# A gated recurrence on eight cores: the product of gate and candidate moved ahead of the scan that splits the state

## The chip, the cores and the metric

The kernel runs on the 8 cores of one Trainium2 chip. Every core runs the same program on 16 of the 128 sequences, and no core talks to another. The metric is the device time of the slowest core in microseconds (us), as the median of several runs.

## The reference, cut to what matters

```python
vz = video @ C_z + b_z
vr = video @ C_r + b_r
vh = video @ C + b
xz = jnp.einsum('btd,de->bte', seq, W_z)
xr = jnp.einsum('btd,de->bte', seq, W_r)
xh = jnp.einsum('btd,de->bte', seq, W)

def step(h, xs):
    xzt, xrt, xht = xs
    z = jax.nn.sigmoid(xzt + h @ U_z + vz)
    r = jax.nn.sigmoid(xrt + h @ U_r + vr)
    hh = jnp.tanh(xht + r * h @ U + vh)
    h_new = (1.0 - z) * h + z * hh
    return (h_new, h_new)
...
x = x + _L0_cond_ref(cond_1024, x, ...)
```

The sequences have 64 steps and 256 features, the state has 256 as well. All is float32; the result is the input plus the state after each step.

## The kernel before, in words

The 256 features lie as 2 halves of 128 partitions, so the state of a core's 16 sequences is a tile of 128 x 32 numbers. The 64 steps are cut into 4 chunks of 16. For each chunk and gate (R, Z, H) a PSUM bank `pre` gathers the gate's sum: the constant part `v`, the projection of `x` (made ahead for a whole chunk by TensorE, in float32 pieces that fill the steps of the chunk before), and in each step the product of the state with `U`.

TensorE multiplies in float16 pieces. The state (scaled by 4096) is split into a high part `h_hi` and a low part `h_lo`, each a float16 tile, and `U` into `u_hi` and `u_lo`. The high part comes from a guess: `hh_guess` and `r_guess` are gates computed from the high parts alone, which lets TensorE start its products with `h_hi` before the exact tanh `hh` is there. Only the short products with the low part wait for the exact value.

One step t of VectorE (DVE) runs so: `rh` = h * r with the exact r, `minus_s` = (z-1) * h, `rh_lo` = rh - `rh_hi` (line 690 and 700); then `q_guess` = z * `hh_guess` and `h_hi` = `q_guess` - `minus_s`, and `s_less_hi` = s - `h_hi` with s = -`minus_s`. In the trace `h_hi` and `rh_hi` are written to the tile `frames`, `s_less_hi` and the exact `hh` to the tile `terms`, z in the scale of the state to the tile `factors`. A scan over pairs (line 760) then multiplies and adds: from `terms` = (hh, s_less_hi) and `factors` = (0, z) it makes z * hh + s_less_hi, which is the low part of the new state; it is written to the tile `row`. `q` = z * hh, `rh_hi` for the next step from `r_guess`, and the whole new state `h_all` = `q` - `minus_s` follow, and the output `y_sb` = state + x (line 710).

Engines meet by semaphores. An instruction of DVE carries one wait; a second wait is an instruction of its own, which stands ahead of it (in the code a `wait_ge` above another one). `h_made` counts `h_hi`, `s_less_hi`, `q` and `h_all`; `hh_ready` counts the exact tanh of ACT (line 605); `h_lo_ready` counts the scan and is what TensorE waits for before its products `pre<-row` (lines 355 and 376), after which ACT makes the exact `r` (line 582, tile `r_ps`).

Two further kinds of DVE work are spread over the steps by hand. Outputs: one for each step behind `h_all`, none in `BLOCK_STEPS` (the next output then covers two steps), and in two halves around a step boundary for those of `HALVED_BEFORE`, the second half between `q_guess` and `h_hi`. The low parts of `x` for the third and fourth chunk (`x_lo`, line 718), in the steps of `X_LO_PIECES`, also between `q_guess` and `h_hi`; those of the second chunk are made ahead of step 0. `DONE` says which output completes which step, and the stores on SP's queue go by it.

Of the kernel before, what the change touches and what calls it, by code (L numbers as in the profile page):

```python
# [23 lines left out]
ALU = mybir.AluOpType  # L24
# [12 lines left out]
CHUNK = 16  # L37

GROUP = 4
# [26 lines left out]

def gated_recurrence(nc, x, small, u_all, w_all, c_all, out):
    CHUNKS, _, _, _, B = x.shape
    T, E = CHUNKS * CHUNK, NC * P
    assert CHUNK * NC * B * 4 == 2048 and u_all.shape == (3, P, NC, E)  # L70

    with ExitStack() as ctx:
        def sb(name, shape, dt=F32):
            return ctx.enter_context(nc.sbuf_tensor(name, shape, dt))
# [4 lines left out]
        def sem(name):  # L79
            return ctx.enter_context(nc.semaphore(name))  # L80
# [37 lines left out]
        z_state, hh, s_less_hi = factors[:, :, :, 1], terms[:, :, :, 0], terms[:, :, :, 1]  # L118
# [4 lines left out]
        q, q_guess = sb("q", [P, NC, B]), sb("q_guess", [P, NC, B])  # L123
# [47 lines left out]
        def chunk_sums(c, g, m):  # L171
            return pre[c % 2][g][:, :, m]
# [53 lines left out]
        h_made, h_lo_ready = sem("h_made"), sem("h_lo_ready")  # L226
# [4 lines left out]
        def hh_guess_count(t):  # L231
            return 2 * t + 1
# [7 lines left out]
        def q_guess_count(t):  # L240
            return 2 * t

        def h_hi_count(t):
            return 4 * t - 1 if t else 1

        def s_less_hi_count(t):
            return 4 * t

        def q_count(t):
            return 4 * t + 1  # L250

        def h_count(t):
            return 4 * t + 2

        def part_count(c):

            return c + 1 if c < 2 else 2 * c

        x_plus_s_ready = sem("x_plus_s_ready")
        y_ready = sem("y_ready")  # L260
# [8 lines left out]

        BLOCK_STEPS = range(2, T, 10)
        X_LO_PIECES = {}
        x_steps = iter(range(2 * CHUNK, T))
        for t in (*range(6, 12), *range(14, 22), 24, 25, *range(26, 32), *range(34, 42)):
            start = next(x_steps)
            X_LO_PIECES[t] = (start, 2 if t in (26, 27) else 1)
            if t in (26, 27):
                next(x_steps)
        HALVED_BEFORE = {2, 4, 5, *range(44, 52), *range(54, 62)}  # L280
        X_LO_COUNTS = (1, CHUNK // GROUP) + tuple(sum(start // CHUNK == c for start, _ in X_LO_PIECES.values())
                                                  for c in (2, 3))

        DONE = [1]
        for t in range(1, T - 1):
            if t in HALVED_BEFORE:
                DONE.append(t)
            if t not in BLOCK_STEPS and t + 1 not in HALVED_BEFORE:
                DONE.append(t + 1)
        DONE += [T - 1, T]  # L290

        PRODUCTS = [(g, m, part, k) for g, part in
                    ((H, HI_HI), (H, LO_HI), (R, HI_HI), (R, LO_HI), (Z, HI_HI), (Z, LO_HI),
# [56 lines left out]
        def _(pe):  # L350
# [39 lines left out]
            def project(c, products):  # L390

                mm = None
                for g, m, part, k in products:
                    weights, moving = ((w_hi, x_hi), (w_lo, x_hi), (w_hi, x_lo))[part]
                    if m == 0 and k == 0:
# [9 lines left out]
                        elif part == HI_LO and (g == R or c == 0):  # L405

                            pe.wait_ge(x_lo_ready[c], X_LO_COUNTS[c])
                    mm = nc.tensor.matmul(chunk_sums(c, g, m), weights[:, g, k, m * P:(m + 1) * P],  # L408
# [217 lines left out]
        def _(dve):  # L626
# [62 lines left out]
            def combine(place, a, b, op, scale=1.0):  # L689
                return nc.vector.scalar_tensor_tensor(out=place, in0=a, scalar=scale, in1=b, op0=ALU.mult, op1=op)  # L690

            def rh_low_and_minus_s(t):
                h_old = h_all[:, t - 1]
                dve.wait_ge(r_ready, t)
                if t == 1 or t - 1 in BLOCK_STEPS:

                    dve.wait_ge(h_made, h_count(t - 1))
                combine(rh[:], h_old, r, ALU.mult).then_inc(rh_made, 1)
                dve.wait_ge(gates_ready, z_count(t))
                nc.vector.scalar_tensor_tensor(out=minus_s[:], in0=z[:], scalar=1.0, in1=h_old, op0=ALU.subtract,  # L700
                                               op1=ALU.mult).then_inc(s_made, 1)
                dve.wait_ge(rh_made, rh_count(t))
                combine(rh_lo[:], rh[:], rh_hi[:], ALU.subtract).then_inc(rh_lo_ready, 1)

            def z_times(place, of_hh):
                return combine(place, z[:], of_hh, ALU.mult, scale=STATE)

            def result(y, h, x, scale=1.0 / STATE):

                return nc.vector.scalar_tensor_tensor(out=y, in0=h, scalar=scale, in1=x, op0=ALU.mult,  # L710
                                                      op1=ALU.add)

            def output(steps, halves=slice(0, NC)):
                return result(y_sb[:, steps, halves], h_all[:, steps, halves], x_sb[:, steps, halves])

            def low_of_x(start, n):
                part = slice(start, start + n)
                nc.vector.tensor_tensor(x_lo[:, part], x_sb[:, part], x_hi[:, part].bitcast(F32),
                                        ALU.subtract).then_inc(x_lo_ready[start // CHUNK], 1)

            dve.wait_ge(x_hi_ready, part_count(1))
            for start in range(CHUNK, 2 * CHUNK, GROUP):
                low_of_x(start, GROUP)

            dve.wait_ge(gates_ready, z_count(0))
            dve.wait_ge(hh_ready, 1)
# [9 lines left out]
            pending = 0  # L736
            for t in range(1, T - 1):
                rh_low_and_minus_s(t)
                dve.wait_ge(gates_ready, hh_guess_count(t))
                z_times(q_guess[:], hh_guess[:]).then_inc(s_made, 1)  # L740

                if t == 1:
                    output(slice(0, 1)).then_inc(y_ready, 1)
                    pending = 1
                if t in HALVED_BEFORE:
                    output(slice(pending, t), slice(1, NC)).then_inc(y_ready, 1)
                    pending = t
                if t in X_LO_PIECES:
                    if X_LO_PIECES[t][0] % CHUNK == 0:
                        dve.wait_ge(x_hi_ready, part_count(X_LO_PIECES[t][0] // CHUNK))  # L750
                    low_of_x(*X_LO_PIECES[t])

                dve.wait_ge(s_made, q_guess_count(t))
                combine(h_hi[:], q_guess[:], minus_s[:], ALU.subtract).then_inc(h_made, 1)
                dve.wait_ge(h_made, h_hi_count(t))
                combine(s_less_hi, minus_s[:], h_hi[:], ALU.subtract, scale=-1.0).then_inc(h_made, 1)

                dve.wait_ge(hh_ready, t + 1)
                dve.wait_ge(h_made, s_less_hi_count(t))
                nc.vector.tensor_tensor_scan(scanned.rearrange("p kb two -> p (kb two)"),  # L760
                                             factors[:].rearrange("p k b two -> p (k b two)"),
                                             terms[:].rearrange("p k b two -> p (k b two)"),
                                             0.0, ALU.mult, ALU.add).then_inc(h_lo_ready, 1)
                combine(q[:], z_state, hh, ALU.mult).then_inc(h_made, 1)
                dve.wait_ge(r_guess_ready, t)
                combine(rh_hi[:], r_guess[:], h_hi[:], ALU.mult).then_inc(rh_made, 1)
                dve.wait_ge(h_made, q_count(t))
                combine(h_all[:, t], q[:], minus_s[:], ALU.subtract).then_inc(h_made, 1)

                if t not in BLOCK_STEPS:  # L770
                    dve.wait_ge(h_made, h_count(t))
                    if t + 1 in HALVED_BEFORE:
                        output(slice(pending, t + 1), slice(0, 1))
                    else:
                        output(slice(pending, t + 1)).then_inc(y_ready, 1)
                        pending = t + 1

            t = T - 1
            rh_low_and_minus_s(t)
            output(slice(pending, t)).then_inc(y_ready, 1)  # L780
            dve.wait_ge(s_made, q_guess_count(t - 1) + 1)
            result(x_plus_s[:], minus_s[:], x_sb[:, t], -1.0 / STATE).then_inc(x_plus_s_ready, 1)
            dve.wait_ge(hh_ready, T)
# [40 lines left out]
```

## Time and profile before

| | |
|---|---|
| median of 3 runs | 147.5 us (147.07 to 149.18) |
| profiled execution | 147.87 us |
| its span, first to last instruction of the slowest core | 146.1 us |
| spans of the 8 cores | 143.5 to 146.1 us |
| busy TensorE, VectorE, ScalarE | 131.2, 117.9, 78.3 us |

The profiled execution is one run: its instructions give the rows below, its time is 1.8 us more than its span. Busy time is the sum of recorded durations; recorded matmuls overlap each other, and so do VectorE's instructions, so a busy share is not a share of a limit.

### The profile page before, as it was taken

Reading aid. Unit: us, or ns where it says so; the run is one execution under the profiler, and the core shown is the slowest. Engines: PE = TensorE matmul, PEld = TensorE weight load, DVE = VectorE, ACT = ScalarE, POOL = GpSimd, SP = SyncE. Lnnn points to the kernel's source line nnn. Section 1 sums busy time; section 2 is a strip of 40 time slices with the busy share of each in tenths; the row PEclk is TensorE's granted clock in tenths of the full one; section 3 lists DMA queues with packets and bytes.
Section 4 is the critical chain, followed back from the end, with each engine's and each line's share of the span. In section 5 each row is a group of like instructions: output and inputs, shape, how many; then the busy total and the mean of one; then the engine's idle time right before and its main releaser. Section 6 shows DMA issues by size and latency. Waiting matters only on the chain.

```text
span 146.1 us, 7311 instructions; the slowest of 8 cores (143.5 to 146.1 us)
## 1 busy us (share of the span) xinstructions
PE 131.2 (90%) x2967; PEld 109.3 (75%) x2967; DVE 117.9 (81%) x761; ACT 78.3 (54%) x437; POOL 3.6 (2%) x9
## 2 busy tenths in 40 slices
PE   7749999999999989999999899999999888888882
PEld 2349898888888778888788778788888666677661
DVE  0544857888898999888998889888888898888883
ACT  3013935565465566665655666754556464645451
POOL 2005200000000000000000000000000000000000
PEclk9975589999999999999999999999999999999999
DMA  4898000000000020000000010000000100000000
GB/s 134 201 289 282 33 0 4 7 2 4 4 0 7 4 76 0 4 2 7 4 4 0 31 52 4 0 4 7 2 4 4 72 4 2 4 4 4 32 29 20
DMA packets 2914, 4.94 MB, mean 34 GB/s; under 512 B 704, under 2 KB 832, under 8 KB 2880
## 3 DMA queue, kind: packets, MB, share of 16 engines
q1 hardware_dynamic: 2880, 4.48, 10.2%
q8 instruction: 23, 0.38, 1.1%
q14 instruction: 11, 0.09, 0.2%
HBM read 3.43 MB, written 1.05 MB: 31 GB/s over the span
## 4 chain that ended last, share of the span: by engine, by line
PE 52%; DVE 31%; ACT 5%; DMA 5%; issue 4%; SPq 1%; DVEq 0%
PE pre L363 16%; PE pre L355 11%; PE pre L408 9%; PE r_ps L386 7%; DVE rh L690 6%; DVE frames L690 5%; ACT r_ps L582 5%; DMA c_raw<-c 5%; DVE minus_s L700 4%; DVE rh_lo L690 4%; DVE q_guess L690 3%; PE pre L419 3%; PE hh_ps L427 2%; DVE y_sb L710 2%; DVE row L760 2%
## 5 line engine op out<-in xcount | busy, mean ns | idle before, releaser
L363 PE MATMUL pre<-frames,u_hi 128*128 128x48 f16 x756 | 45.2, 183 | 0.0
L363 PE MATMUL pre<-frames,u_lo 128*128 128x48 f16 x756 | 45.1, 183 | 0.0
L363 PEld LDWEIGHTS pre<-frames,u_hi 128*128 128x128 f16 x756 | 32.4, 96 | 0.0
L363 PEld LDWEIGHTS pre<-frames,u_lo 128*128 128x128 f16 x756 | 32.4, 96 | 0.0
L605 ACT ACTIVATE terms<-pre 128x32 f32<-128x32 f32 x64 | 12.9, 202 | 24.8 <-PE pre L355 23.6
L760 DVE TENSOR_TENSOR_SCAN row<-factors,terms 128x64 f16<-128x64 f32 x62 | 18.1, 291 | 6.4
L355 PEld LDWEIGHTS pre<-rh_lo,u_hi 128*128 128x128 f16 x252 | 10.4, 96 | 14.9 <-DVE rh_lo L690 13.2
L582 ACT ACTIVATE r_ps<-pre 128x32 f32<-128x32 f32 x63 | 11.5, 182 | 18.7 <-PE pre L355 16.6
L355 PE MATMUL pre<-rh_lo,u_hi 128*128 128x16 f16 x252 | 16.3, 173 | 5.4 <-DVE rh_lo L690 5.4
L386 PE MATMUL r_ps<-frames,u_hi 128*128 128x48 f16 x248 | 16.6, 185 | 2.9 <-DVE frames L690 1.4
L612 ACT ACTIVATE r_guess<-r_ps 128x32 f32<-128x32 f32 x62 | 12.3, 198 | 10.0 <-PE r_ps L386 3.9
L386 PEld LDWEIGHTS r_ps<-frames,u_hi 128*128 128x128 f16 x248 | 10.5, 96 | 8.7 <-DVE frames L690 3.4
L355 PE MATMUL pre<-row,u_hi 128*128 128x16 f16 x252 | 16.3, 173 | 0.0
L386 PE MATMUL hh_ps<-frames,u_hi 128*128 128x48 f16 x248 | 16.0, 183 | 0.2 <-DVE frames L690 0.2
L710 DVE SCALAR_TENSOR_TENSOR y_sb<-h_all,x_sb 128x32 f32<-128x32 f32 (+2 forms) x76 | 14.0, 185 | 1.9
L376 PE MATMUL pre<-row,u_hi 128*128 128x48 f16 (+1 forms) x252 | 15.4, 179 | 0.0
L690 DVE SCALAR_TENSOR_TENSOR rh<-h_all,r_ps 128x32 f32<-128x32 f32 x63 | 11.9, 189 | 3.1 <-ACT r_ps L582 1.7
L594 ACT ACTIVATE factors<-z 128x32 f32<-128x32 f32 x62 | 14.2, 229 | 0.0
L690 DVE SCALAR_TENSOR_TENSOR terms<-minus_s,frames 128x32 f32<-128x32 f32 x62 | 12.0, 194 | 2.1
L408 PE MATMUL pre<-x_hi,w_hi 128*128 128x256 f32 x48 | 12.9, 346 | 0.0
L585 ACT ACTIVATE z<-pre 128x32 f32<-128x32 f32 x64 | 12.7, 198 | 0.4 <-PE pre L408 0.2
L419 PE MATMUL pre<-const-float32-0.0 128*128 128x512 f16 x29 | 12.0, 500 | 0.8 <-PEq L816 0.8
(65 smaller groups left out, 234.4 us busy)
## 6 DMA issues: line engine op xcount, KB each, us to landing
x_sb<-x_t SPq DMA_DIRECT2D x4, 256.0 KB, 8.9
u_raw<-u SPq DMA_DIRECT2D x3, 256.0 KB, 3.3
c_raw<-c SPq DMA_DIRECT2D x3, 256.0 KB, 6.9
w_raw<-w SPq DMA_DIRECT2D x3, 256.0 KB, 8.8
out<-y_sb SPq DMA_DIRECT2D x3, 256.0 KB, 2.0
out<-y_sb SPq DMA_DIRECT2D x1, 192.0 KB, 1.9
out<-y_sb SPq DMA_DIRECT2D x1, 48.0 KB, 1.6
small_sb<-small SPq DMA_DIRECT2D x1, 19.0 KB, 6.0
```

Source lines behind the costliest of these rows:

```text
L355: mm = nc.tensor.matmul(sums(t, g)[:, m], weights[:, g, k, m * P:(m + 1) * P], moving[:, k], start=False, stop=last and k == NC - 1, skip_ ...
L363: mm = nc.tensor.matmul(out_wide, weights[:, g, k, m * P:(m + 1) * P], framed[name][:, k, part], start=False, stop=False, skip_group_check ...
L376: mm = nc.tensor.matmul(bank[:, at - before:at + B + behind], u_hi[:, g, k, m * P:(m + 1) * P], h_lo_row[:, start - before:start + B + beh ...
L386: mm = nc.tensor.matmul(out_wide, u_hi[:, g, k, m * P:(m + 1) * P], framed[name][:, k, part], start=False, stop=False, skip_group_check=True)
L408: mm = nc.tensor.matmul(chunk_sums(c, g, m), weights[:, g, k, m * P:(m + 1) * P], chunk_of(moving, c)[:, :, k], start=False, stop=False, s ...
L419: return nc.tensor.matmul(bank[:], zero.to_broadcast([P, P]), zero.to_broadcast([P, 512]), start=True, stop=True)
L582: nc.scalar.activation(r, sums(t, R), ACT.Sigmoid, scale=back_r).then_inc(r_ready, 1)
L594: nc.scalar.activation(z_state, z[:], ACT.Copy, scale=STATE).then_inc(z_state_ready, 1)
L605: nc.scalar.activation(hh, sums(t, H), ACT.Tanh, scale=back_h).then_inc(hh_ready, 1)
L690: return nc.vector.scalar_tensor_tensor(out=place, in0=a, scalar=scale, in1=b, op0=ALU.mult, op1=op)
L710: return nc.vector.scalar_tensor_tensor(out=y, in0=h, scalar=scale, in1=x, op0=ALU.mult, op1=ALU.add)
L760: nc.vector.tensor_tensor_scan(scanned.rearrange("p kb two -> p (kb two)"), factors[:].rearrange("p k b two -> p (k b two)"), terms[:].rea ...
```

## The change

In each of the 62 steps the instruction for `q` moves from behind the scan to ahead of it. The wait for the exact tanh now stands ahead of `q`, the wait for `s_less_hi` ahead of the scan. The scan reads the tanh as well; it comes behind `q` on the same engine. The lists that spread outputs and low parts of `x` are changed too: `BLOCK_STEPS` every 11 steps in place of 10, other steps and more double pieces in `X_LO_PIECES`, fewer steps in `HALVED_BEFORE`, six pieces in place of four for the second chunk, and the output of step 62 is made in step 62 and no longer in step 63.

```diff
-        BLOCK_STEPS = range(2, T, 10)
+        BLOCK_STEPS = range(2, T, 11)
...
-        for t in (*range(6, 12), *range(14, 22), 24, 25, *range(26, 32), *range(34, 42)):
+        for t in (*range(6, 13), *range(15, 22), *range(26, 33), *range(36, 41)):
             start = next(x_steps)
-            X_LO_PIECES[t] = (start, 2 if t in (26, 27) else 1)
-            if t in (26, 27):
+            X_LO_PIECES[t] = (start, 2 if t in (6, 7, *range(26, 30)) else 1)
+            if t in (6, 7, *range(26, 30)):
                 next(x_steps)
-        HALVED_BEFORE = {2, 4, 5, *range(44, 52), *range(54, 62)}
-        X_LO_COUNTS = (1, CHUNK // GROUP) + tuple(sum(start // CHUNK == c for start, _ in X_LO_PIECES.values())
+        HALVED_BEFORE = {2, 43, 44, *range(48, 55)}
+        X_LO_COUNTS = (1, 6) + tuple(sum(start // CHUNK == c for start, _ in X_LO_PIECES.values())
...
-        DONE += [T - 1, T]
+        DONE.append(T)
...
-            for start in range(CHUNK, 2 * CHUNK, GROUP):
-                low_of_x(start, GROUP)
+            for start, n in ((0, 4), (4, 4), (8, 2), (10, 2), (12, 2), (14, 2)):
+                low_of_x(CHUNK + start, n)
...
                 dve.wait_ge(hh_ready, t + 1)
+                combine(q[:], z_state, hh, ALU.mult).then_inc(h_made, 1)
                 dve.wait_ge(h_made, s_less_hi_count(t))
                 nc.vector.tensor_tensor_scan(scanned.rearrange("p kb two -> p (kb two)"),
                                              factors[:].rearrange("p k b two -> p (k b two)"),
                                              terms[:].rearrange("p k b two -> p (k b two)"),
                                              0.0, ALU.mult, ALU.add).then_inc(h_lo_ready, 1)
-                combine(q[:], z_state, hh, ALU.mult).then_inc(h_made, 1)
                 dve.wait_ge(r_guess_ready, t)
...
             rh_low_and_minus_s(t)
-            output(slice(pending, t)).then_inc(y_ready, 1)
             dve.wait_ge(s_made, q_guess_count(t - 1) + 1)
```

## Rows read from the trace of the kernel before

**Rows 1.** The page, part 1: busy us (share of the span), instructions.
```profile
PE 131.2 (90%) x2967; PEld 109.3 (75%) x2967; DVE 117.9 (81%) x761; ACT 78.3 (54%) x437; POOL 3.6 (2%) x9
```
**Rows 2.** Busy time by stretch: stretch, its length, engines, granted clock, DMA.
```profile
24.06:62.72 38.66, 37.10 (x935) 31.49 (x932) 34.34 (x236) 22.99 (x137) 0.00 (x0) 1.00 0.03 10
62.72:101.38 38.66, 37.25 (x933) 31.49 (x929) 34.33 (x235) 23.53 (x139) 0.00 (x0) 1.00 0.03 11
101.38:141.97 40.59, 35.62 (x956) 29.42 (x953) 35.73 (x245) 21.97 (x136) 0.00 (x0) 1.00 0.05 15
```
**Rows 3.** The scan's line: duration in ns, min/median/max, first and last start.
```profile
L760 DVE TENSOR_TENSOR_SCAN row<-factors,terms x62: 291/291/292, 24.1 to 142.0; 128x64 f16<-128x64 f32 x62
```
**Rows 4.** Timeline of DVE in one step: start us, us, instruction.
```profile
80.97 0.19 DVE L690 SCALAR_TENSOR_TENSOR rh<-h_all,r_ps 128x32 f32<-128x32 f32 x1
...
81.20 0.19 DVE L690 SCALAR_TENSOR_TENSOR rh_lo<-rh,frames 128x32 f16<-128x32 f32 x1
81.31 0.18 DVE L690 SCALAR_TENSOR_TENSOR q_guess<-z,hh_guess 128x32 f32<-128x32 f32 x1
81.41 0.18 DVE L718 TENSOR_TENSOR x_lo<-x_sb,x_hi 128x32 fp32r<-128x32 f32 x1
81.53 0.19 DVE L690 SCALAR_TENSOR_TENSOR frames<-q_guess,minus_s 128x32 f16<-128x32 f32 x1
81.75 0.19 DVE L690 SCALAR_TENSOR_TENSOR terms<-minus_s,frames 128x32 f32<-128x32 f32 x1
82.05 0.29 DVE L760 TENSOR_TENSOR_SCAN row<-factors,terms 128x64 f16<-128x64 f32 x1
82.26 0.17 DVE L690 SCALAR_TENSOR_TENSOR q<-factors,terms 128x32 f32<-128x32 f32 x1
82.34 0.18 DVE L690 SCALAR_TENSOR_TENSOR frames<-r_guess,frames 128x32 f16<-128x32 f32 x1
82.45 0.19 DVE L690 SCALAR_TENSOR_TENSOR h_all<-q,minus_s 128x32 f32<-128x32 f32 x1
82.68 0.19 DVE L710 SCALAR_TENSOR_TENSOR y_sb<-h_all,x_sb 128x32 f32<-128x32 f32 x1
82.90 0.19 DVE L690 SCALAR_TENSOR_TENSOR rh<-h_all,r_ps 128x32 f32<-128x32 f32 x1
```
**Rows 5.** Timeline of ACT in the same step; in brackets idle time before and its releaser.
```profile
81.74 0.21 ACT L605 ACTIVATE terms<-pre 128x32 f32<-128x32 f32 x1 [0.39 <-PE pre L355]
82.08 0.20 ACT L612 ACTIVATE r_guess<-r_ps 128x32 f32<-128x32 f32 x1
...
82.69 0.18 ACT L582 ACTIVATE r_ps<-pre 128x32 f32<-128x32 f32 x1
```
**Rows 6.** Timeline of PE in the same step; four matmuls are merged in a row.
```profile
82.09 0.26 PE L363 MATMUL pre<-frames,u_hi 128*128 128x48 f16 x4
82.19 0.26 PE L363 MATMUL pre<-frames,u_lo 128*128 128x48 f16 x4
82.39 0.26 PE L355 MATMUL pre<-row,u_hi 128*128 128x16 f16 x4
```
**Rows 7.** The chain that ended last, at the first scan: start us, us, what.
```profile
23.76 0.20 DVE terms L690
...
23.99 0.02 DVEq L759
...
24.06 0.29 DVE row L760
```
**Rows 8.** Timeline of DVE: a double piece of `x_lo` and what follows.
```profile
73.67 0.22 DVE L718 TENSOR_TENSOR x_lo<-x_sb,x_hi 128x64 fp32r<-128x64 f32 x1
73.81 0.18 DVE L690 SCALAR_TENSOR_TENSOR frames<-q_guess,minus_s 128x32 f16<-128x32 f32 x1
```
**Rows 9.** Timeline of DVE ahead of the loop: the first high part of the state.
```profile
20.78 0.19 DVE L690 SCALAR_TENSOR_TENSOR frames<-z,terms 128x32 f16<-128x32 f32 x1 [0.49 <-ACT terms L605]
```
**Rows 10.** Timeline of DVE in step 63.
```profile
143.83 0.19 DVE L690 SCALAR_TENSOR_TENSOR q<-z,terms 128x32 f32<-128x32 f32 x1 [0.38 <-ACT terms L605]
```

## The prediction

> **What bounds the kernel now.** I read the profile in this order: the page's busy shares, then the stretch of 62 equal recurrence steps, then one step engine by engine, and last the two ends of the program. The busy shares settle nothing: TensorE is recorded busy 90% of the span and VectorE 81% [rows 1], so either could be the limit, or neither. The reader should next see how regular the loop is. Its three stretches run at a full granted clock with the same DVE and PE load [rows 2], and the 62 scans start from 24.1 to 142.0 us [rows 3], that is 117.9 us for 61 intervals, or 1.93 us a step. Whatever is won or lost in one step is paid 62 times; the steps are four fifths of the 146.1 us span.
>
> So one step has to be walked. From one `rh` to the next it is 80.97 to 82.90 us [rows 4], 1.93 us. I follow what each piece waits for, by adding start and duration and comparing the sum with the next start:
> - `rh` starts at 80.97. From it hang two paths. On one, `rh_lo` goes to TensorE, whose last product releases the tanh `hh` on ACT, which runs 81.74 to 81.95 [rows 5]. On the other, `q_guess`, `h_hi` and `s_less_hi` follow each other on DVE, and `s_less_hi` runs 81.75 to 81.94 [rows 4]. The two arrive within 0.01 us of each other, 0.98 us behind `rh`.
> - The scan starts at 82.05, 0.10 us behind both, and ends at 82.34 [rows 4].
> - TensorE takes up the scan's result at 82.39, 0.05 us later [rows 6]. Here the idle columns mislead, since recorded matmuls overlap: the view puts no idle time before this row. The groups before start at 82.09 and 82.19; a next one 0.10 us on would start at 82.29, and it starts at 82.39 [rows 6]. TensorE stood for the scan.
> - `r` starts on ACT 0.30 us later, at 82.69, takes 0.18 [rows 5], and 0.03 us later the next `rh` starts at 82.90 [rows 4].
>
> The sum 0.98 + 0.10 + 0.29 + 0.05 + 0.30 + 0.18 + 0.03 is 1.93 us, the whole step. The ring is closed, and the scan is in it. DVE's own queue is not: the `y_sb` output starts at 82.68, an instruction behind it could start some 0.10 us later, at 82.78, and `rh` starts at 82.90, when `r` has come [rows 4, 5]. DVE idles there.
>
> **The change, part by part.** *The order of `q` and scan.* Before, the scan needs two semaphores, so one wait is an instruction of its own. In the chain of waits it stands at 23.99 us, with `s_less_hi` starting at 23.76 in front of it and the scan at 24.06 behind [rows 7]. `s_less_hi` lasts 0.19 us, so the scan starts 0.10 us or so after its end; a wait carried by the waiting instruction itself costs 0.03 (`h_hi` ends at 81.72, `s_less_hi` starts at 81.75; `r` ends at 82.87, `rh` starts at 82.90) [rows 4, 5]. The bare wait is thus worth 0.07 us in every step, on the ring.
>
> After, `q` carries the wait for the tanh and starts 0.03 us behind it. The scan carries the wait for `s_less_hi`, which is over by then, and is queued behind `q`. What is new is the distance from `q` to a scan that waits for nothing else, which the trace of before doesn't show. The nearest rows are neighbours that don't depend on each other: 0.11 (`rh_lo` to `q_guess`), 0.10 (`q_guess` to `x_lo`), 0.08 (`q` to the next instruction `rh_hi`) [rows 4]; with 0.12 for the pair `x_lo` to `h_hi`, which a dependency closes. I take 0.10, since `q` will be released by a wait and not follow a scan, as in the 0.08 row. The start of the scan is then 0.03 + 0.10 = 0.13 us behind the tanh, against 0.10 now: 0.03 us later. Against that, an instruction that is queued is recorded a little shorter than one released by a wait (0.18 for `q_guess` and `x_lo`, 0.19 for `rh` and `h_hi`) [rows 4], and it is the scan's end that TensorE waits for; so I put the loss at 0.025 us a step. Bounds: with 0.08 it is 0.01, with 0.12 it is 0.05. A scan that follows closer than any pair shown, at 0.06, gains 0.01; I keep that as the end below nothing, since two-operand scans behind an ordinary instruction are not in the trace. Times 62 steps: 1.55 us, between a gain of 0.6 and a loss of 3.1.
>
> *What stands behind the scan.* `rh_hi` no longer has `q` in front of it. It needs `r_guess`, which ends at 82.28, and starts at 82.34 [rows 4, 5]. With the scan 0.03 later and 0.21 us from the scan to the next instruction, as from 82.05 to 82.26, it starts at 82.29 to 82.31, a little earlier. `h_all` and `y_sb` follow 0.03 to 0.05 us earlier; they end before `r` in any case, so this buys nothing. The shadow that hides `q` now is that same idle time; the change gives it up and puts `q` on the ring.
>
> *The pieces of DVE work between the steps.* I counted both lists by running the loops: outputs go from 77 instructions to 68, low parts of `x` inside the loop from 30 to 26, and those of chunk 1 ahead of the loop from 4 to 6. A piece between `q_guess` and `h_hi` is free now: 81.31 to 81.41 to 81.53 is no longer than the wait of `h_hi` for `q_guess`, which ends at 81.49 and is seen 0.03 later [rows 4]. A piece behind `h_all` lies in the idle time ahead of `rh`. So fewer of them earn nothing. A double piece takes 0.14 us to the next start (73.67 to 73.81) [rows 8], 0.02 more than a single one. Six steps have it instead of two. It delays `h_hi` and `s_less_hi`, which then has 0.10 us of room, as the scan goes by the tanh and `q`. Nothing, or at most 4 x 0.02 = 0.1 us.
>
> *The ends.* The two more pieces of chunk 1 cost about 0.1 us each ahead of step 0, where DVE idles 0.49 us for the first tanh [rows 9]: hidden. If that cover were gone, 0.2 us. At the end, the output of step 62 moves out of step 63. There the last `q` waits 0.38 us for its tanh [rows 10], so DVE work ahead of it is hidden already. The store of steps 60 to 62 leaves half a microsecond sooner; SP's queue has only the last store behind it. I put this at nothing, with 0.2 us at most to gain.
>
> *The sum.* The profiled execution took 147.87 us, 146.1 of span and 1.8 around it. 147.87 + 1.55 is 149.4. It was 0.37 above the median of the runs, 147.5, and I forecast against the median: 147.5 + 1.55 = 149.05, say 149.0 us.
>
> **The rivals.** *Even.* The scan follows `q` within 0.06 to 0.08 us, and what the bare wait cost pays for `q`: minus 0.01 to plus 0.01 a step, 146.9 to 148.1 us. For it speaks the 0.08 row; against it that the row's first instruction came behind a scan.
>
> *The scan is held until `q` is done.* `q` starts 0.03 us behind the tanh, takes 0.19, and 0.03 later the scan starts: 0.25 against 0.10, 62 x 0.15 = 9.3 us, 156.8 us, slower. It decides as soon as the distance is over 0.12. Against it: `rh_hi` starts at 82.34, when `q` (82.26, 0.17 long) still runs, and so it is with every free pair [rows 4]. This is what the Trainium skill says, in "VectorE: DVE Perf Modes", The DRAIN you can't avoid: the next operation doesn't issue until the pipe has emptied, and a semaphore costs nothing extra. By that rule the removed wait is worth nothing and the operation put in front costs its full length. Both halves differ from this trace, where free pairs stand 0.08 to 0.11 us apart and the bare wait costs 0.07.
>
> *The wait stays an instruction.* If the two waits were still split off, the scan would come up to 0.07 us later again: 0.10 a step, 6.2 us, 153.7 us. Each of the two instructions has one semaphore in the new text, which speaks against it.
>
> *DVE's queue is the bound.* Then the wait (62 x 0.07 = 4.3 us) and the 13 loop pieces fewer (13 x 0.10 = 1.3) are a gain of 5.6 us, 141.9. Against it: DVE idles ahead of `rh` until `r` has come, in the step shown and, with equal periods, in all.
>
> **How the numbers follow.** Forecast (loss of 0.01 to 0.05 a step, 148.1 to 150.6 us) 75%; even 14%; held scan 4%; wait stays 3%; DVE queue 4%. A measurement of this kernel tells about 2% from no change, here under 144.55 or over 150.45 us. Faster by over 2% is the last rival, 0.04. Slower is the two slow rivals and the top of the forecast, 0.02: together 0.09. Within 2%: 0.87. The range takes in the forecast and the even case, 146.9 to 150.6, and leaves out little more than one in ten.
>
> **What would show it.** In the profile after, the bare wait ahead of the scan is gone; `q` starts 0.03 us behind the tanh; the scan 0.10 us behind `q`; TensorE still starts 0.05 us behind the scan's end; the scans are 1.95 to 1.96 us apart. If they are under 1.93 apart, the distance from `q` to scan was less than 0.07, and my forecast has the wrong sign. If `rh` starts later than 0.03 us behind `r`, DVE's queue has become a bound and the pieces matter after all. If TensorE no longer starts 0.05 us behind the scan, something else is late, and the ring is another one.

## The result and the profile after

The changed kernel takes 149.28 us (median of 20 runs, 148.42 to 150.71) against 147.51 before (20 runs, 146.76 to 149.18). The ratio is 1.0113, with a 95% interval of 1.009 to 1.0136: slower by 1.8 us by the medians, clear of no change though less than 2%. The forecast was 149.0. The profiled execution took 149.4 us, with a span of 147.6.

The place to look first is the scan's own line, whose first and last start give the step. Here it is for the changed kernel (minimum, median and maximum duration in ns, then first and last start in us):

```profile
L761 DVE TENSOR_TENSOR_SCAN row<-factors,terms x62: 281/283/288, 24.0 to 143.5; 128x64 f16<-128x64 f32 x62
```

The first scan starts where it did [rows 3], the last one 1.5 us later. The busy time by stretch, from the first scan to the last as in [rows 2] (stretch, length, engines, granted clock, DMA):

```profile
23.97:62.60 38.63, 37.11 (x923) 31.07 (x920) 34.50 (x231) 22.68 (x136) 0.00 (x0) 1.00 0.03 10
...
101.80:143.51 41.71, 36.62 (x965) 29.83 (x966) 36.73 (x242) 22.04 (x137) 0.00 (x0) 1.00 0.05 15
```

The granted clock is full as before, so it has no part in this. From the first scan to the last, 61 intervals take 119.54 us (23.97 to 143.51) against 117.91 (24.06 to 141.97): 1.960 us a step against 1.933, a loss of 0.027 us in each. Together they are 1.63 us longer, nearly the whole 1.77 by which the medians differ. The duration of the scan is 0.008 us shorter than before, 283 against 291 ns.

One step of the changed kernel on DVE (start, duration, instruction), to be laid beside [rows 4]:

```profile
82.43 0.19 DVE L690 SCALAR_TENSOR_TENSOR terms<-minus_s,frames 128x32 f32<-128x32 f32 x1
82.65 0.19 DVE L690 SCALAR_TENSOR_TENSOR q<-factors,terms 128x32 f32<-128x32 f32 x1
82.76 0.28 DVE L761 TENSOR_TENSOR_SCAN row<-factors,terms 128x64 f16<-128x64 f32 x1
82.99 0.19 DVE L690 SCALAR_TENSOR_TENSOR frames<-r_guess,frames 128x32 f16<-128x32 f32 x1
83.10 0.18 DVE L690 SCALAR_TENSOR_TENSOR h_all<-q,minus_s 128x32 f32<-128x32 f32 x1
83.32 0.19 DVE L710 SCALAR_TENSOR_TENSOR y_sb<-h_all,x_sb 128x32 f32<-128x32 f32 x1
83.61 0.19 DVE L690 SCALAR_TENSOR_TENSOR rh<-h_all,r_ps 128x32 f32<-128x32 f32 x1
```

No bare wait is recorded ahead of the scan any more. ACT and TensorE in the same step:

```profile
82.42 0.20 ACT L605 ACTIVATE terms<-pre 128x32 f32<-128x32 f32 x1 [0.42 <-PE pre L355]
...
83.40 0.18 ACT L582 ACTIVATE r_ps<-pre 128x32 f32<-128x32 f32 x1 [0.17 <-PE pre L355]
```

```profile
82.86 0.26 PE L363 MATMUL pre<-frames,u_lo 128*128 128x48 f16 x4
83.10 0.26 PE L355 MATMUL pre<-row,u_hi 128*128 128x16 f16 x4
```

The tanh ends at 82.62. `q` starts 0.03 behind it, the scan 0.11 behind `q` and so 0.14 behind the tanh (0.10 before). The scan ends at 83.04 and TensorE takes it up 0.06 later, 0.24 us behind the group ahead of it (0.20 before [rows 6]): TensorE stands longer for the scan than it did. `r` comes 0.30 behind that, and `rh` 0.03 behind the end of `r`, as before [rows 4, 5]. Between the output and `rh` DVE has more room than before, 0.29 us from start to start against 0.22: `h_all` and `y_sb` did come earlier, and bought nothing.

### The profile page after: what moved, and what is told of

It is laid out like the page before. It is cut to its first block, busy times and chain, and to the rows that moved or that the text cites. A ratio compares the mean times of both kernels' runs of the same rounds, so it can differ in the third digit from the quotient of the medians.

```text
span 147.6 us, 7237 instructions; the slowest of 8 cores (145.0 to 147.6 us)
## 1 busy us (share of the span) xinstructions
PE 132.9 (90%) x2967; PEld 108.9 (74%) x2967; DVE 119.5 (81%) x750; ACT 77.9 (53%) x437; POOL 3.8 (3%) x9
## 4 chain that ended last, share of the span: by engine, by line
PE 60%; DVE 21%; ACT 6%; DMA 6%; issue 4%; SPq 2%
PE pre L363 18%; PE pre L355 14%; PE pre L408 11%; PE r_ps L386 8%; DMA c_raw<-c 6%; DVE rh L690 6%; ACT r_ps L582 5%; DVE frames L690 4%; DVE minus_s L700 4%; DVE rh_lo L690 3%; PE pre L419 3%; DVE q_guess L690 2%; PE hh_ps L386 2%; PE r_ps L427 1%; DVE x_lo L718 1%
## 5 line engine op out<-in xcount | busy, mean ns | idle before, releaser
L605 ACT ACTIVATE terms<-pre 128x32 f32<-128x32 f32 x64 | 12.9, 201 | 25.3 <-PE pre L355 23.9
L761 DVE TENSOR_TENSOR_SCAN row<-factors,terms 128x64 f16<-128x64 f32 x62 | 17.6, 283 | 0.0
L710 DVE SCALAR_TENSOR_TENSOR y_sb<-h_all,x_sb 128x32 f32<-128x32 f32 (+2 forms) x67 | 12.6, 189 | 1.9
L690 DVE SCALAR_TENSOR_TENSOR q<-factors,terms 128x32 f32<-128x32 f32 x62 | 12.0, 193 | 1.8
L355 PEld LDWEIGHTS pre<-row,u_hi 128*128 128x128 f16 x252 | 10.4, 96 | 3.9
```

The lines of the kernel that those rows point to most:

```text
L355: mm = nc.tensor.matmul(sums(t, g)[:, m], weights[:, g, k, m * P:(m + 1) * P], moving[:, k], start=False, stop=last and k == NC - 1, skip_ ...
L605: nc.scalar.activation(hh, sums(t, H), ACT.Tanh, scale=back_h).then_inc(hh_ready, 1)
```

## The experiments

The theory: the end of the scan is in the ring that sets every step; a bare wait ahead of it costs 0.07 us there, an instruction of 32 columns its slot (the time from its start to the next one's) of 0.11. The rivals: the lists of pieces make the loss, or a wait has no price of its own. The first four kernels share their runs of the kernel before, the last four likewise.

**Order alone, and lists alone.** The change holds two edits, so each was run without the other. The kernel with the order alone keeps the old lists:

```diff
                 dve.wait_ge(hh_ready, t + 1)
+                combine(q[:], z_state, hh, ALU.mult).then_inc(h_made, 1)
                 dve.wait_ge(h_made, s_less_hi_count(t))
                 nc.vector.tensor_tensor_scan(
...
-                combine(q[:], z_state, hh, ALU.mult).then_inc(h_made, 1)
```

> The new order of q and scan with the old lists. Ring theory (the scan's end is in the ring that sets every step; q ahead of it costs its slot of 0.11 us, the bare wait gave back 0.07, and the scan starts 0.14 us behind the tanh against 0.10): the whole loss is here, scans 1.960 us apart as in the changed kernel, 149.2 us, ratio 1.011. Rival (the lists of pieces make the loss, the order is even): scans 1.933 us apart, 147.5 us, ratio 1.000.

Measured: 149.1 us, ratio 1.0099 (1.0072 to 1.0126). The scans' line runs from 24.0 to 143.7 us, and all steps but the third are as in the changed kernel. The order makes the whole loss.

The kernel with the lists alone has the changed kernel's lists and the old order:

```diff
-        BLOCK_STEPS = range(2, T, 10)
+        BLOCK_STEPS = range(2, T, 11)
...
-        HALVED_BEFORE = {2, 4, 5, *range(44, 52), *range(54, 62)}
+        HALVED_BEFORE = {2, 43, 44, *range(48, 55)}
```

> The new lists with the old order, the bare wait ahead of the scan. Ring theory: 13 pieces fewer in the loop lie in idle time, nothing changes: scans 1.933 us apart, 147.5 us, ratio 0.998 to 1.002. Rival (the lists make the loss): 149.2 us, ratio 1.011. Second rival (the lists gain, and the order loses more than it seems): 13 x 0.10 = 1.3 us faster, 146.2, ratio 0.991.

Measured: 148.01 us, ratio 1.0026 (1.0008 to 1.0044). The scans:

```profile
L760 DVE TENSOR_TENSOR_SCAN row<-factors,terms x62: 291/292/292, 23.8 to 141.9; 128x64 f16<-128x64 f32 x62
```

They run as long as before within 0.13 us, of which 0.09 lies in the third step. So 13 instructions fewer between the first scan and the last gain nothing. The 0.4 us by which the kernel is slower lie outside the steps: the span of the slowest core is 145.8 us in the median, as before, and the time of a run is 2.12 to 2.27 us more than that span, against 1.75 to 1.88 before. The changed kernel has the same lists and 1.75 to 1.85, so the lists alone don't explain it; what does is open. The rival by which the lists cause the loss falls.

**The bare wait taken away with nothing in its place.** `s_less_hi` and the exact tanh count up one semaphore, so the scan needs a single wait. Neither can be a step ahead of the other, since both need the scan before; so a count of two a step (`terms_count`) stands for both.

```diff
-                combine(s_less_hi, minus_s[:], h_hi[:], ALU.subtract, scale=-1.0).then_inc(h_made, 1)
+                combine(s_less_hi, minus_s[:], h_hi[:], ALU.subtract, scale=-1.0).then_inc(terms_made, 1)
...
-                dve.wait_ge(hh_ready, t + 1)
-                dve.wait_ge(h_made, s_less_hi_count(t))
+                dve.wait_ge(terms_made, terms_count(t))
                 nc.vector.tensor_tensor_scan(
```

> Old lists and old order, but s_less_hi and the exact tanh count up the same semaphore, so that the scan carries one wait for both and the bare wait goes without anything taking its place. Ring theory: the scan starts 0.03 us behind the later of the two in place of 0.10. A step gains up to 0.07 us; in every fourth step TensorE begins its products later and would be ready for the scan's result only 0.03 us sooner than now, so about 46 x 0.07 + 16 x 0.03 = 3.7 us: 143.8 us, ratio 0.975. Rival (a wait on a semaphore costs nothing of its own, the 0.10 us are the scan's start): scans 1.933 us apart, 147.5 us, ratio 1.000.

Measured: 144.15 us, ratio 0.9752 (0.9722 to 0.9781). Two steps of this kernel, on DVE (the first is one of every fourth):

```profile
78.03 0.19 DVE L692 SCALAR_TENSOR_TENSOR frames<-q_guess,minus_s 128x32 f16<-128x32 f32 x1
78.26 0.19 DVE L692 SCALAR_TENSOR_TENSOR terms<-minus_s,frames 128x32 f32<-128x32 f32 x1
78.48 0.29 DVE L761 TENSOR_TENSOR_SCAN row<-factors,terms 128x64 f16<-128x64 f32 x1
...
79.93 0.19 DVE L692 SCALAR_TENSOR_TENSOR frames<-q_guess,minus_s 128x32 f16<-128x32 f32 x1
80.15 0.19 DVE L692 SCALAR_TENSOR_TENSOR terms<-minus_s,frames 128x32 f32<-128x32 f32 x1
80.38 0.29 DVE L761 TENSOR_TENSOR_SCAN row<-factors,terms 128x64 f16<-128x64 f32 x1
```

And on TensorE, in both steps:

```profile
78.37 0.26 PE L387 MATMUL r_ps<-frames,u_hi 128*128 128x48 f16 x4 [0.16 <-DVE frames L692]
...
78.77 0.26 PE L364 MATMUL pre<-frames,u_lo 128*128 128x48 f16 x4
78.87 0.24 PE L356 MATMUL pre<-row,u_hi 128*128 128x16 f16 x4
...
80.18 0.27 PE L387 MATMUL r_ps<-frames,u_hi 128*128 128x48 f16 x4
...
80.59 0.26 PE L364 MATMUL pre<-frames,u_lo 128*128 128x48 f16 x4
80.73 0.26 PE L356 MATMUL pre<-row,u_hi 128*128 128x16 f16 x4
```

The rival by which a wait has no price of its own falls. `s_less_hi` ends at 80.34 and the scan starts at 80.38: 0.04 behind in place of 0.10. In this step TensorE still stands for the scan (0.14 us behind the group ahead, 0.06 behind the scan's end at 80.67). In the first of the two it no longer does: its group follows the one ahead by 0.10, as it would anyway, and 0.10 behind the scan's end at 78.77. It came to its products 0.34 us behind the start of `h_hi` (78.03 to 78.37) against 0.25 (79.93 to 80.18) in the other. There TensorE's own queue has become the bound, which the next kernel but one tests.

**A slot of one column.** A multiplication of one column ahead of the scan carries the wait for the tanh; `q` stays behind.

```diff
                 dve.wait_ge(hh_ready, t + 1)
+                combine(carrier[:, 0, 0:1], z_state[:, 0, 0:1], hh[:, 0, 0:1], ALU.mult)
                 dve.wait_ge(h_made, s_less_hi_count(t))
```

> Old lists; an extra multiplication of one column a partition (its result is used nowhere) stands ahead of the scan and carries the wait for the tanh, the scan carries the wait for s_less_hi, q stays behind the scan. It measures what a slot costs without the 32 columns. Ring theory: a slot of 32 columns is 0.109 us, of which the columns are some 0.03, so the scan follows by 0.07 to 0.08 and starts 0.10 to 0.11 behind the tanh, as with the bare wait: 147.5 to 148.0 us, ratio 1.000 to 1.003. Rival (the price is by instruction, not by column): scan 0.14 behind the tanh, 149.2 us, ratio 1.011.

Measured: 147.0 us, ratio 0.9959 (0.9934 to 0.9984), a little below what was expected. One step on DVE:

```profile
81.16 0.19 DVE L691 SCALAR_TENSOR_TENSOR terms<-minus_s,frames 128x32 f32<-128x32 f32 x1
81.38 0.16 DVE L691 SCALAR_TENSOR_TENSOR carrier<-factors,terms 128x1 f32<-128x1 f32 x1
81.45 0.28 DVE L762 TENSOR_TENSOR_SCAN row<-factors,terms 128x64 f16<-128x64 f32 x1
```

An instruction of one column moves the scan by 0.07 us, one of 32 columns by 0.11 (82.65 to 82.76 above). By these two, about 0.07 of the slot doesn't depend on the columns. The tanh of this step ends at 81.35, so the scan starts 0.10 behind it, as with the bare wait: the wait costs what an instruction of one column costs. The scan behind the carrier is recorded with 284 ns and not 291, which is 0.43 us in 62 steps, most of the small gain.

**Both kinds of wait put right.** Where code asks for two waits, the first is carried by the instruction and the second is the bare one. In every fourth step TensorE has two ahead of its products with `h_hi`, and the bare one was that for `h_hi`, the later to come: the trace with the one semaphore has 17 bare waits of 51 ns at the line of that wait, and the trace with the swap has them at the line of the other. On top of the one semaphore, they are swapped:

```diff
+                pe.wait_ge(h_made, h_hi_count(t))
                 if t == 1 or t % GROUP == GROUP - 2:
                     pe.wait_ge(guess_seeded[R], min(1 + (t + 2) // GROUP, T // GROUP))
-                pe.wait_ge(h_made, h_hi_count(t))
```

> The kernel with one semaphore for tanh and s_less_hi; besides, TensorE's two waits ahead of the products with h_hi (every fourth step) are swapped, so that the wait for h_hi is carried by the first of these and the bare one is that for the seeds of the guess, which are there before. With one semaphore alone, every fourth step is 0.03 us longer than the others (1.89 against 1.86), since TensorE comes 0.09 us later to its products there. Ring theory: these 15 steps become like the others, 0.5 us, 143.6 us, ratio 0.971 to 0.973. Rival (the bare wait on TensorE isn't what makes it late): as with one semaphore alone, 144.15, ratio 0.975.

Measured: 143.58 us, ratio 0.9712 (0.9657 to 0.9766). The same step as the first of the two above, on DVE and TensorE:

```profile
77.71 0.19 DVE L692 SCALAR_TENSOR_TENSOR frames<-q_guess,minus_s 128x32 f16<-128x32 f32 x1
...
78.17 0.29 DVE L761 TENSOR_TENSOR_SCAN row<-factors,terms 128x64 f16<-128x64 f32 x1
```

```profile
77.96 0.27 PE L387 MATMUL r_ps<-frames,u_hi 128*128 128x48 f16 x4
...
78.38 0.26 PE L364 MATMUL pre<-frames,u_lo 128*128 128x48 f16 x4
78.52 0.26 PE L356 MATMUL pre<-row,u_hi 128*128 128x16 f16 x4
```

TensorE comes 0.25 us behind `h_hi` here too, and stands for the scan again. The step is even. The intervals of the two runs overlap, so the time alone doesn't tell this kernel from the one before it; the rows do: the scans run from 24.0 to 138.4 us with the one semaphore and from 23.9 to 137.9 with the swap. This is the fastest version of the study, 2.9% below the kernel before.

**The place of `q` alone.** One semaphore, and `q` ahead of the scan, carrying the joint wait.

```diff
                 dve.wait_ge(terms_made, terms_count(t))
+                combine(q[:], z_state, hh, ALU.mult).then_inc(h_made, 1)
                 nc.vector.tensor_tensor_scan(
...
-                combine(q[:], z_state, hh, ALU.mult).then_inc(h_made, 1)
```

> One semaphore for tanh and s_less_hi, and q ahead of the scan as in the changed kernel: q carries the joint wait, the scan none. Against the kernel with one semaphore and q behind the scan it differs by the place of q alone. Ring theory: the slot of q, 0.11 us less the 0.01 by which a queued scan is shorter, is paid in full in three steps of four and less in the fourth: scans 1.96 us apart as in the changed kernel, 149.2 us, ratio 1.011. Rival (q is partly hidden, and the changed kernel loses by the wait for s_less_hi on the scan): between 145 and 148 us.

Measured: 149.81 us, ratio 1.0132 (1.0066 to 1.0197), against 0.9752 with `q` behind the scan; 0.6 us more than expected, of which 0.2 lie in the third step. The place of one instruction of 32 columns makes 5.7 us between the two kernels. The scans:

```profile
L762 DVE TENSOR_TENSOR_SCAN row<-factors,terms x62: 282/284/285, 23.6 to 143.7; 128x64 f16<-128x64 f32 x62
```

They are about 1.965 us apart but for the third step. With `q` behind, three steps of four took about 1.865, so there the whole slot is paid, less what the scan is shorter; every fourth, where TensorE was late, took about 1.895, so there 0.07 is paid and the rest was waited for already. The changed order thus takes nearly the same time with a wait for `s_less_hi` on the scan (1.960 a step) and without.

**A bare wait behind `q`.** The changed kernel, with one more wait ahead of the scan:

```diff
                 combine(q[:], z_state, hh, ALU.mult).then_inc(h_made, 1)
                 dve.wait_ge(h_made, s_less_hi_count(t))
+                dve.wait_ge(gates_ready, hh_guess_count(t))
                 nc.vector.tensor_tensor_scan(
```

> The changed kernel with one more wait ahead of the scan, on a count that was reached long before, so that a bare wait stands between q and scan again. Ring theory: the wait is handled while q is still running and the scan follows q's slot as before or a few hundredths later: 149.3 to 150.5 us, ratio 1.011 to 1.02. Rival (a bare wait costs its 0.07 us wherever it stands): scans 2.03 us apart, 153.6 us, ratio 1.04.

Measured: 149.58 us, ratio 1.0144 (1.0077 to 1.0212), as the changed kernel within the interval. The slowest core's span is 147.4 us in the median, against 147.5 in the changed kernel; the time beyond the span is 2.2 us, against 1.8. The wait and two instructions around it (the wait's line, then DVE's timeline):

```profile
L761 DVEq EVENT_SEMAPHORE  x62: 21/21/21, 23.2 to 142.8; - x62
```

```profile
80.08 0.19 DVE L690 SCALAR_TENSOR_TENSOR q<-factors,terms 128x32 f32<-128x32 f32 x1
...
80.19 0.28 DVE L762 TENSOR_TENSOR_SCAN row<-factors,terms 128x64 f16<-128x64 f32 x1
```

All 62 waits are there, and the scan follows `q` by 0.11 as without them. The last wait starts at 142.8 us, when the last `q` runs (142.78 to 142.97). So a bare wait whose count was reached long before cost nothing here, since it is handled while the instruction ahead of it runs; the 0.07 us were paid where DVE had nothing else left to do.

**Two instructions ahead.** The changed kernel, with the product made a second time into a tile that is used nowhere.

```diff
                 combine(q[:], z_state, hh, ALU.mult).then_inc(h_made, 1)
+                combine(spare[:], z_state, hh, ALU.mult)
                 dve.wait_ge(h_made, s_less_hi_count(t))
```

> The changed kernel with the product q made a second time into a tile that is used nowhere, between q and scan. Ring theory: each instruction ahead of the scan costs a slot of 0.10 to 0.11 us in each of the 62 steps: scans 2.06 us apart, 149.3 + 6.5 = 155.8 us, ratio 1.055. Rival (there is room behind the tanh and only the first instruction uses it up): less than 153 us.

Measured: 156.13 us, ratio 1.0559 (1.0497 to 1.0622), of which 0.4 us lie outside the span, as with the lists alone. In one step:

```profile
81.66 0.19 DVE L691 SCALAR_TENSOR_TENSOR q<-factors,terms 128x32 f32<-128x32 f32 x1
81.77 0.19 DVE L691 SCALAR_TENSOR_TENSOR spare<-factors,terms 128x32 f32<-128x32 f32 x1
81.87 0.28 DVE L763 TENSOR_TENSOR_SCAN row<-factors,terms 128x64 f16<-128x64 f32 x1
```

Each instruction costs its slot, 0.10 to 0.11 us, in every step: the scans are 2.06 us apart.

## Why the prediction came out as it did

*The ring.* Shown. The seven kernels that alter what stands between the tanh and the scan move the time the way the scan's end moves, from 143.6 to 156.1 us, and TensorE starts 0.06 to 0.07 us behind the scan's end in the steps read, wherever it isn't late itself.

*The price of the order.* The forecast put the scan 0.13 us behind the tanh, with 0.10 from `q` to the scan. Measured: 0.14, with 0.11, the upper of the free pairs in the trace of before (0.11, `rh_lo` to `q_guess`) and not the middle one. The shorter duration of a queued scan was there, 0.008 us (283 against 291 ns) where 0.005 was put down. The loss of 0.025 a step is 0.027. So the later start was put 0.01 too low and the shortening 0.003; the two misses cancel in part, and that the time came out within 0.3 us of the forecast owes something to luck. The 0.08 of the pair from `q` to `rh_hi`, which the case called even rested on, is seen only where the first of the two stands right behind a scan: with `q` released by a wait it is 0.11.

*What stands behind the scan and the pieces.* Right that they earn nothing. The kernel with the lists alone came out 0.3% slower where nothing was forecast, and this lies outside the span, where the changed kernel doesn't have it.

*The rivals.* The scan isn't held until `q` is done: it starts 0.11 behind its start, with 0.08 of `q` still to run. The Trainium skill, "VectorE: DVE Perf Modes", The DRAIN you can't avoid, has the next operation wait for the pipe to empty, but adds that an operation which is not held starts earlier; the prediction took over the first half alone, and these rows agree with the second. Its remark that the semaphore costs nothing extra is of eight copies with a semaphore after each; here a wait on the ring did cost: the kernel with one semaphore differs by a wait in each step and is 2.5% faster. That DVE's queue is the bound falls with the lists alone. The rival by which a wait stays an instruction was wrong in its price: I put it at up to 0.07 us a step, and the kernel with the wait added again shows no difference. The bare wait is handled while `q` runs.

*What I didn't see.* The trace of before held a faster version, since it shows both that the bare wait costs 0.07 us on the ring and that little else needs that time. The prediction priced the wait and asked only what the change puts in its place.

## What to carry to other kernels

Close the ring of one step by adding start and duration from row to row until the sum is the period. What lies in it is paid in every step; what lies beside it, here 13 instructions of VectorE, was worth nothing, though the engine is recorded busy 81%. Where two waits stand ahead of one instruction, put first in the code the one that comes last, since the second becomes a bare wait; and where both arrive together, let both count up one semaphore. An instruction placed ahead to carry a wait cost here as much as the wait that it saves (one column, 147.0 against 147.6 us) or more (32 columns).

## What the runs showed of the hardware

In four kernels (the order alone, and the three with one semaphore) one step, the third, was 0.2 to 0.3 us longer, on all cores. In the kernel with the order alone, `minus_s` started 0.31 us behind `rh` there, though z, whose count is the only one that it waits for, had ended 0.22 us before that start:

```profile
26.81 0.19 DVE L690 SCALAR_TENSOR_TENSOR rh<-h_all,r_ps 128x32 f32<-128x32 f32 x1 [0.25 <-ACT r_ps L582]
27.12 0.19 DVE L700 SCALAR_TENSOR_TENSOR minus_s<-z,h_all 128x32 f32<-128x32 f32 x1
```

```profile
26.70 0.20 ACT L585 ACTIVATE z<-pre 128x32 f32<-128x32 f32 x1
26.84 0.20 ACT L591 ACTIVATE hh_guess<-hh_ps 128x32 f32<-128x32 f32 x1
```

In the next step the two are 0.11 to 0.12 apart again, and neither the kernel before nor the changed one has it. On all 8 cores of the four kernels `minus_s` starts there 0.06 to 0.08 us behind the end of `hh_guess`, which counts up the same semaphore as z, one count later. So it looks as if it were released by that later count; why, and why only in this step of these kernels, was not tried and is open. It costs one step and no more. The 0.09 us that the lists alone lose in their third step are another matter: there `hh_guess` itself ends later (0.36 us behind the start of `rh`, 0.26 before) and `q_guess` follows it by 0.03.
